# Sums four units behind, long jobs in steps 1, 2, 5 and 6, and turned dtu made in step 7

### What does this kernel compute?

```python
# first block: layer norm, q/k/v, softmax(q) over features, softmax(k) over time
att = einsum('bnhd,bnhl->bhdl', k, v); y = einsum('bnhd,bhdl->bnhl', q, att)
x = x + silu(ln(y) * (1 + scale) + shift) @ W_out + b_out      # scale, shift from silu(emb) @ W_emb
# second block
shift, scale, gate = split(silu(c) @ ada_w.T + ada_b)
xn = ln(x) * (1 + scale) + shift
x_in, z = split(xn @ in_proj_w.T)
u  = silu(causal_conv4(x_in) + conv_b)
dt_r, B, C = split(u @ x_proj_w.T)                              # 64, 16, 16
dt = softplus(dt_r @ dt_proj_w.T + dt_proj_b)
h[t] = h[t-1] * exp(dt[t] * A) + (dt[t] * u[t]) * B[t]          # 1024 channels x 16 states
y[t] = sum_over_states(h[t] * C[t]) + u[t] * D_param
out = x + gate * ((y * silu(z)) @ out_proj_w.T)
```

### What was edited?

- TensorE sums each unit four units behind the scan (three before). A tile's long jobs are run by halves in steps 1, 2, 5 and 6 (before in steps 0 to 3). T is run in step 7, and ScalarE copies it in step 0 of the next tile (before step 1). The jobs are renumbered, so they meet other banks. Z jobs are copied out in steps 4 and 7, output jobs added in steps 4 and 7.
- dtu in PSUM is no longer a product on VectorE: ScalarE copies it there from the SBUF product that GpSimd makes anyway. ScalarE also copies the spread gate.
- GpSimd takes the low part of w_inx after the four roots of the second normalisation, and makes the diagonals of B later, the second after its first product with C.
- The products of the condition with w_ada and w_gate are spread otherwise over VectorE's stages.

```diff
--- before.py
+++ after.py
@@ -39,7 +39,7 @@
     TURNED = (1, 5)
     ON_DVE = tuple(k for k in range(UN) if k not in TURNED)
     ND, NP_ = len(ON_DVE), len(TURNED)
-    LAG = 3
+    LAG = 4
     assert (TT, DT, CT, XP) == (4, 4, 8, 96)
 
 
@@ -181,12 +181,14 @@
 
         FIRST = ["P", "Z0", "T0", "D1", "Z1"]
         LONG = [[], ["Z2"], ["Z3"], ["Z4", "Z5"], ["Z6", "Z7"], ["A0", "A1"], ["A2", "A3"], ["M2", "M3"]]
-        Y_AT, T_AT, D_AT, LAST_O = 4, 6, 7, ["B0", "B1"]
-
-        def short(c):
-            return ([f"Y{c - 1}"] if c else []) + ([f"T{c + 1}"] if c + 1 < CT else []) + ([f"D{c + 2}"] if c + 2 < CT else [])
-
-        number = {n: k for k, n in enumerate(FIRST + [n for c in range(CT) for n in LONG[c] + short(c)] + LAST_O)}
+        LONG_AT = {1: (0, 0), 2: (0, 1), 5: (1, 0), 6: (1, 1)}
+        Y_AT, T_AT, D_AT, LAST_O = 4, 7, 7, ["B0", "B1"]
+
+        def jobs(c):
+            return (LONG[c][:1] + ([f"Y{c - 1}"] if c else []) + LONG[c][1:]
+                    + ([f"T{c + 1}"] if c + 1 < CT else []) + ([f"D{c + 2}"] if c + 2 < CT else []))
+
+        number = {n: k for k, n in enumerate(FIRST + [n for c in range(CT) for n in jobs(c)] + LAST_O)}
         HALF, MIDDLE = 4, 6
 
         SILU_Z = {(1, 6): range(0, 3), (3, 7): range(3, 6), (4, 7): range(6, CT)}
@@ -236,8 +238,8 @@
 
 
         SOFTPLUS_AT, ADD_DT_AT = 2, 3
-        EVACUATE_Z_AT, ADD_O_AT = (4, 6), (3, 5)
-        EVACUATE_T_AT, EVACUATE_Y_AT = 1, 4
+        EVACUATE_Z_AT, ADD_O_AT = (4, 7), (4, 7)
+        EVACUATE_T_AT, EVACUATE_Y_AT = 0, 4
         FINISH_AT, GATE_Y_AT = [6] * (CT - 2) + [5], [7] * (CT - 2) + [5]
         FOLD_AT, COPY_DTU_AT = 1, 4
         LATE_O_AT = (6, 7)
@@ -246,10 +248,10 @@
 
         FIRST_Z_AT, FIRST_D_AT = (1, 3), 2
         P_BEHIND = [[], [], [], [], [], [0], [1, 2], [3, 4, 5, 6, 7]]
-        GATE_BEHIND = [[0, 1], [], [], [2, 3]]
+        GATE_BEHIND = [[], [], [], [0], [1], [2], [3], []]
         gate_in = [S["wgate_in"]] * 2
         EMB_BEFORE_K = 4
-        ADA_BEHIND_V, ADA_BEHIND_Y = [[], [0], [1], [2]], [3, 4, 5, 6, 7]
+        ADA_BEHIND_V, ADA_BEHIND_Y, ADA_BEHIND_X = [[], [0], [1], [2, 3]], [4, 5], [6, 7]
         block = ctx.enter_context(nc.Block())
 
         @block.sync
@@ -557,13 +559,14 @@
                         run("Z1", range(DT))
                     if u >= LAG:
                         reduce(u - LAG)
-                    if k // 2 < len(LONG[c]):
-                        name = LONG[c][k // 2]
+                    if k in LONG_AT and LONG_AT[k][0] < len(LONG[c]):
+                        i, part = LONG_AT[k]
+                        name = LONG[c][i]
                         half = products(name) // 2
-                        run(name, range(half * (k % 2), half * (k % 2 + 1)))
+                        run(name, range(half * part, half * (part + 1)))
                     if k == Y_AT and c:
                         run(f"Y{c - 1}", [0])
-                    if k == T_AT + (c == 0) and c + 1 < CT:
+                    if k == T_AT and c + 1 < CT:
                         run(f"T{c + 1}", [0])
                     if k == D_AT and c + 2 < CT:
                         run(f"D{c + 2}", [0])
@@ -573,11 +576,12 @@
                         for o in range(HALF, MIDDLE):
                             late_o(t, o)
 
+            reduce(LAST - 3)
             reduce(LAST - 2)
             turn_last()
-            for t in (0, 1):
-                late_o(t, MIDDLE)
+            late_o(0, MIDDLE)
             reduce(LAST - 1)
+            late_o(1, MIDDLE)
             pe.wait_ge(S["bx_done"], dve_products(LAST))
             late_o(2, MIDDLE)
             late_o(3, MIDDLE)
@@ -655,6 +659,13 @@
                     conv_silu(j - 1)
             conv_silu(CT - 1)
 
+            def spread_dtu(c):
+
+                act.wait_ge(S["dtu_copied"], c + 1)
+                if c:
+                    act.wait_ge(S["bx_done"], c * ND)
+                act.activation(dtu, dtu_sb, ACT.Identity).then_inc(S["dtu_done"], 1)
+
             def evacuate(name, out):
                 act.wait_ge(*is_filled(name))
                 src = bank_of(name)[0:out.shape[0], :]
@@ -670,7 +681,6 @@
                     act.activation(sp[c % 2], bank_of(name), ACT.Abs, bias=column("dt_b", c)).then_inc(S["dt_abs"], 1)
                 elif part == 1:
                     if c >= DTS:
-                        act.wait_ge(S["dtu_done"], c - DTS + 1)
                         act.wait_ge(S["dtu_copied"], c - DTS + 1)
                         act.wait_ge(S["a_ready"], (c - DTS + 1) * UN)
                     act.activation(dt[:, c % DTS, :], bank_of(name), ACT.Relu, bias=column("dt_b", c)).then_inc(is_evacuated(name)[0], 1)
@@ -716,6 +726,12 @@
                     e.then_inc(S["a_ready"], 1)
                     if u == 0:
                         evacuate("T0", dtuT[:, 0, :])
+                        act.wait_ge(S["gate_mm"], 1)
+                        act.activation(gate_bc, gate_bank, ACT.Identity).then_inc(S["gate_sb"], 1)
+                        act.wait_ge(S["gate_sb"], 1)
+                        spread_dtu(0)
+                    if k == UN - 1 and c < CT - 1:
+                        spread_dtu(c + 1)
                     if u in FIRST_Z_AT:
                         j = FIRST_Z_AT.index(u)
                         evacuate(f"Z{j}", sz[:, j, :])
@@ -856,9 +872,6 @@
             for m in ADA_BEHIND_Y:
                 matvec(adav, w_ada, m, ada_in, S["ada_done"])
 
-            dve.wait_ge(S["ada_done"], 2 * DT)
-            columns(adav, adav[:, DT:], adav[:, 0:DT], scale1, shift1, "b_ada", "g1", "b1", 1)
-
             def xmT_parts(half):
                 for m in range(DT):
                     dve.wait_ge(S["xmT_done"], DT * half + m + 1)
@@ -876,12 +889,13 @@
                 if t % 2:
                     normalise(2, xh, x_sb, t - 1, S["xh_done"])
                     normalise(2, xh, x_sb, t, S["xh_done"])
-                for m in GATE_BEHIND[t]:
-                    matvec(gatev, w_gate, m, gate_in, S["gate_col"])
+                if t == 0:
+                    for m in ADA_BEHIND_X:
+                        matvec(adav, w_ada, m, ada_in, S["ada_done"])
+                    dve.wait_ge(S["ada_done"], 2 * DT)
+                    columns(adav, adav[:, DT:], adav[:, 0:DT], scale1, shift1, "b_ada", "g1", "b1", 1)
                 if t == 2:
                     xmT_parts(0)
-            dve.wait_ge(S["gate_col"], DT)
-            dve.tensor_tensor(gatev[:, :], gatev[:, :], cols[:, col["b_gate"]:col["b_gate"] + DT], ALU.add).then_inc(S["gate_done"], 1)
             xmT_parts(1)
 
             for j in range(CT):
@@ -891,17 +905,13 @@
                     dve.scalar_tensor_tensor(u[:, s:T], bankA[:, j % 4, 0:T - s], column("conv_w", 4 * j + 3 - s), u[:, s:T],
                                              ALU.mult, ALU.add).then_inc(S["conv_tap"], 1)
                     dve.wait_ge(S["conv_tap"], 3 * j + s)
+                for m in GATE_BEHIND[j]:
+                    matvec(gatev, w_gate, m, gate_in, S["gate_col"])
+            dve.wait_ge(S["gate_col"], DT)
+            dve.tensor_tensor(gatev[:, :], gatev[:, :], cols[:, col["b_gate"]:col["b_gate"] + DT], ALU.add).then_inc(S["gate_done"], 1)
             dve.wait_ge(*is_filled("P"))
             dve.tensor_copy(xd[0:XP, :], bank_of("P")[0:XP, :]).then_inc(is_evacuated("P")[0], 1)
 
-
-            def make_dtu(c):
-                dve.wait_ge(S["dt_done"], c + 1)
-                if c:
-                    dve.wait_ge(S["bx_done"], c * ND)
-                else:
-                    dve.wait_ge(S["gate_sb"], 1)
-                dve.tensor_tensor(dtu, dt[:, c % DTS, :], uy[:, c, :], ALU.mult).then_inc(S["dtu_done"], 1)
 
             def times_b(u):
 
@@ -953,8 +963,6 @@
                     if c and k in ADD_O_AT:
                         for name in [n for n in LONG[c] if n[0] in "AM"][ADD_O_AT.index(k):][:1]:
                             add_o(name)
-                    if k == UN - 1 and c < CT - 1:
-                        make_dtu(c + 1)
                     coming = next_on_dve(u)
                     if u and coming <= LAST and made < coming and coming // UN <= (u + 1) // UN:
                         times_b(coming)
@@ -970,10 +978,6 @@
                             dve.wait_ge(S["reduced"], u - WR + 1)
                         decay_of, put_in = turned_decay, slot[u % SLOTS]
                     dve.tensor_tensor_scan(flat(work[u % WR]), flat(decay_of), flat(put_in), 0.0, ALU.mult, ALU.add).then_inc(S["scanned"], 1)
-                    if u == 0:
-                        dve.wait_ge(S["gate_mm"], 1)
-                        dve.tensor_copy(gate_bc, gate_bank).then_inc(S["gate_sb"], 1)
-                        make_dtu(0)
 
             dve.wait_ge(S["scanned"], LAST + 1)
             dve.wait_ge(S["y_done"], CT - 1)
@@ -1031,20 +1035,28 @@
                 pool.wait_ge(S["q_rec"], t + 1)
                 q = q_sb[:, t, :].rearrange("p (h e) -> p h e", h=HEADS)
```

(16 more changed lines are left out.)

### What does the profiler show before the change?

One profiled execution on the slowest core, in us unless ns is written; L12 is line 12 of the kernel. 1 busy time (PEld: TensorE's weight loads), 2 busy tenths in 40 slices (PEclk: granted clock), 3 DMA queues, 4 the chain that ended last, 5 costly groups with the idle time before them and its releaser, 6 DMA issues.

```text
span 376.2 us, 4175 instructions; the slowest of 8 cores (364.0 to 376.2 us)
## 1 busy us (share of the span) xinstructions
PE 314.5 (84%) x1486; PEld 232.0 (62%) x1486; DVE 322.0 (86%) x331; ACT 185.0 (49%) x348; POOL 233.9 (62%) x135
## 2 busy tenths in 40 slices
PE   6999998599989998877877858958949939929896
PEld 2888888444887535365565647647737727727652
DVE  6679964996669449998999999998999999999996
ACT  3623857242045252555775654585585445443420
POOL 3294447511000033688798998988989879879760
PEclk9988888768868866885985996996997987988999
DMA  7999998800000078770000000000000000000003
GB/s 210 321 338 208 339 341 250 283 0 0 3 0 2 10 230 262 217 293 1 0 2 0 0 1 2 0 0 2 0 0 3 0 0 2 0 1 2 0 0 113
DMA packets 6342, 32.31 MB, mean 86 GB/s; under 512 B 721, under 2 KB 849, under 8 KB 4274
## 3 DMA queue, kind: packets, MB, share of 16 engines
q1 hardware_dynamic: 6176, 31.92, 27.0%
q10 hardware_dynamic: 146, 0.13, 0.1%
HBM read 30.93 MB, written 1.11 MB: 85 GB/s over the span
## 4 chain that ended last, share of the span: by engine, by line
PE 48%; DVE 24%; issue 14%; DMA 5%; ACT 5%; POOL 2%; SPq 1%; DVEq 0%; POOLq 0%; ACTq 0%
DVE arena L972 13%; PE bankA L414 5%; PE bankA L520 5%; DVE arena L921 5%; PE bankB L370 5%; PE bankA L329 4%; PE bankB L535 4%; DMA arena<-bc_d 4%; PE bankB L455 3%; PE bankB L438 2%; PE bankB L329 2%; PE bankA L323 2%; PE bankB L507 2%; PE bankA L470 2%; PE bankB L359 1%
## 5 line engine op out<-in xcount | busy, mean ns | idle before, releaser
L1074 POOL TENSOR_TENSOR arena<-arena 128x1024 f32<-128x1024 f32 x63 | 151.2, 2401 | 36.6 <-DVE arena L972 36.6
L972 DVE TENSOR_TENSOR_SCAN arena<-bankA,arena 128x1024 f32<-128x1024 f32 x48 | 109.3, 2280 | 0.2
L715 ACT ACTIVATE bankA<-arena,neg_a 128x511 f32<-128x511 f32 x96 | 62.1, 680 | 69.2 <-DVE arena L972 66.8
L535 PEld LDWEIGHTS bankB<-ident,arena 128*128 128x128 f32 x496 | 61.7, 151 | 18.0 <-issue 9.4
L535 PE MATMUL bankB<-ident,arena 128*128 128x128 f32 x496 | 68.3, 288 | 4.9 <-ACT arena L726 4.6
L520 PE MATMUL bankA<-arena 128*128 128x128 f32 x256 | 46.2, 355 | 28.3 <-DVE arena L972 18.1
L520 PEld LDWEIGHTS bankA<-arena 128*128 128x128 f32 x256 | 43.3, 262 | 38.5 <-issue 22.3
L921 DVE TENSOR_TENSOR arena<-bankB,arena 128x1024 f32<-128x1024 f32 x47 | 56.8, 1208 | 1.5 <-DMA arena<-bc_d 0.6
L972 DVE TENSOR_TENSOR_SCAN arena<-decay,bankA 128x1024 f32<-128x1024 f32 x16 | 36.5, 2280 | 7.2 <-issue 7.2
L768 DVE SCALAR_TENSOR_TENSOR arena<-arena 128x1024 f32<-128x1024 f32 x20 | 29.9, 1529 | 2.5 <-issue 2.5
L455 PE MATMUL bankB<-arena,w_inz 128*128 128x512 f32 x64 | 31.7, 625 | 0.0
(11 more groups left out here) (159 smaller groups left out, 506.4 us busy)
## 6 DMA issues: line engine op xcount, KB each, us to landing
arena<-bc_d SPq DMA_DIRECT2D x14, 512.0 KB, 15.3
arena<-in_w_emb SPq DMA_DIRECT2D x4, 1024.0 KB, 20.7
arena<-in_w_ada SPq DMA_DIRECT2D x4, 1024.0 KB, 31.3
w_inx<-in_w_inx SPq DMA_DIRECT2D x1, 2048.0 KB, 16.3
arena<-in_w_gate SPq DMA_DIRECT2D x1, 2048.0 KB, 11.0
w_inz<-in_w_inz SPq DMA_DIRECT2D x1, 2048.0 KB, 16.4
arena<-in_w_out SPq DMA_DIRECT2D x1, 2048.0 KB, 9.4
arena<-in_x SPq DMA_DIRECT2D x4, 256.0 KB, 4.2
```

The source lines that it names most:

```text
L535: mm = pe.matmul(ybank[:, t * P:(t + 1) * P], work[u % WR][:, n, t * P:(t + 1) * P], ident[:, :], is_transpose=True, start=(k == 0 and n = ...
L715: e = act.activation(decay_of[:, n, 1:T], dt[:, c % DTS, 1:T], ACT.Exp, scale=neg_a[:, s:s + 1])
L972: dve.tensor_tensor_scan(flat(work[u % WR]), flat(decay_of), flat(put_in), 0.0, ALU.mult, ALU.add).then_inc(S["scanned"], 1)
L1074: pool.tensor_tensor(work[u % WR], work[u % WR], c_bc[:, NU * k:NU * (k + 1), :], ALU.mult).then_inc(S["hc_done"], 1)
```

### How fast was the old version?

| | before |
|---|---|
| time, median of 3 runs (lowest to highest) | 380.44 us (378.84 to 381.59) |
| the profiled execution's own time | 377.96 us |
| its span, slowest core (all cores) | 376.2 us (364.0 to 376.2) |
| TensorE matmuls busy | 314.5 us (84%) |
| VectorE busy | 322.0 us (86%) |
| ScalarE busy | 185.0 us (49%) |
| GpSimd busy | 233.9 us (62%) |
| VectorE, 48 scans and 16 scans of turned products, mean | 2280 ns |
| GpSimd, 63 products with C, mean | 2401 ns |
| VectorE busy from 212 to 240 us | 27.21 of 28.00 us |

### Did it help?

The edit cost 0.62% of the run time.

The changed kernel took 383.25 us (median of 11 runs, 381.90 to 388.83), the kernel before 380.71 us (median of 11 runs). The ratio is 1.0062, with a 95% interval from 1.0035 to 1.0088: slower by 0.6%, about 2.4 us. Disturbed executions, with a die at a lower clock, are left out of all ratios, so a median of a few runs can lie a little off its ratio.

What follows compares the result with a forecast made beforehand. VectorE was taken to bound the scan loop, and one chain through TensorE, broken by VectorE, the part ahead of it. Terms -3.4 - 2.5 - 1.2 + 3.2 summed to -3.9 us; the forecast was 376.0 us, range 370 to 381.

Steps and rivals of the forecast that it cites:

- front -3.4: Ahead of the loop: two tiny VectorE operations fall from 2.37 and 2.27 to some 0.2 us each, saving 3.4 us.
- dtu off VectorE in tiles 2, 5 and 6 -2.5: Loop: VectorE drops the dtu product, 0.82 us per tile; ScalarE's replacement is hidden in these three tiles, saving 2.5 us.
- fewer late turned products in tiles 3 and 4 -1.2: Loop: ScalarE's step 7 is crowded there, so only the removed wait for late turned products counts, 1.2 us together.
- end +3.2: After the loop: one more sum and an output job awaiting step 7's addition move the last sums' turning back about 3.2 us.
- Tile 1, where the prediction gave nothing: Loop, tile 1: with a SiLU in step 6, taking the dtu product off VectorE gives nothing.
- the loads of B set the pace: Loop, tile 0: it is paced by the loads of B; no gain was counted there.
- how the kernel could end slower, at 383.5 us: Whole kernel: ScalarE stalls 1.5 us in each of tiles 1, 3, 4, end costs 3.2 us, front gives nothing; slower 0.09.

### Why was the prediction wrong?

It forecast 376.0 us, 370 to 381, from four terms: front -3.4, dtu off VectorE in tiles 2, 5 and 6 -2.5, fewer late turned products in tiles 3 and 4 -1.2, end +3.2. They add up to -3.9 us, which from 380.44 us gives 376.5; the last half us has no term. The time rose by 2.4 us to 383.25 us, 6.3 us from the sum. Of these, by the runs, 3.1 us lie in TensorE's rearranged loop with its end, 2.2 us in dtu, which was to save 2.5 us and saved 0.3, and 1.0 us in the front.

**The main cause of the slower time: the jobs of the last channel tile.** M2 and M3 are the two output jobs that TensorE runs there. With only these put back to steps 0 to 3 and their additions to steps 3 and 5, the kernel took 378.13 us, ratio 0.9946, against 1.0062 for the changed kernel: 1.2%, 4.4 us (some 1.5 us either way), more than the whole loss. In the changed kernel the addition of M3 stands in step 7 behind the last scan but one; the last output job needs M3's bank, and two sums, a copy, the turning back and the last sum stand behind that job on TensorE. From the last scan's start to the end it took 17.5 us instead of 14.4. The prediction foresaw that the last output job waits for the late addition, and named one more sum behind the last step as a second cause; it gave the two 3.2 us, and in the profile the end grew by 3.1. The extra sum costs 0.2 us by itself, and 0.9 us behind the late job (with sums three behind and all else as changed the end took 16.6 us). The term missed the tile ahead of the end.

**The last tile ahead of the end, 0.9 us, was not foreseen.** It took 20.7 us instead of 19.8, and 19.8 again with the last tile's jobs put back. The turned product of step 5 in the timeline of TensorE, first in the kernel with these jobs put back (core 2):

```profile
351.18 2.02 PE L525 MATMUL bankA<-arena 128*128 128x128 f32 x16 [1.84 <-DVE arena L985]
```

And in the changed kernel (core 5), with the turning of Y6, the summed result of tile 6:

```profile
351.14 3.58 PE L522 MATMUL bankA<-arena 128*128 128x128 f32 x16 [2.80 <-DVE arena L980]
...
355.43 0.60 PE L315 MATMUL bankB<-ident,arena 128*128 128x128 f32 x4
```

With no long job in step 3 TensorE stood idle for 2.80 us, not 1.84, and its granted clock was 0.51 through the product: the windows of the changed kernel, where the column behind the engines' busy times is the granted clock, show it.

```profile
349.00:351.10 2.10, 0.00 (x0) 0.00 (x0) 2.10 (x2) 1.75 (x4) 1.38 (x2) 0.98 0.00 0
351.10:354.50 3.40, 3.36 (x16) 3.39 (x17) 3.40 (x3) 0.00 (x0) 2.32 (x1) 0.51 0.00 0
354.50:356.00 1.50, 1.50 (x16) 1.50 (x16) 0.40 (x1) 1.07 (x2) 1.02 (x1) 1.00 0.00 0
```

That is the lower level, 1.2 GHz; the other kernel's product ran at a granted clock of 1.00, 2.4 GHz. All cores agree: 2.75 to 2.90 us of idle time and 3.49 to 3.64 us for the product in the changed kernel, 1.62 to 1.84 us and 2.02 us in the other. The turning of Y6 stands behind the product and came at 355.43, and VectorE waited 1.2 us for it, against 0.2 us.

**The front (-3.4): the chain was right, the size was not.** GpSimd's subtraction for the low part of w_inx was moved away from two small operations of VectorE. These fell from 2.37 and 2.27 us to 0.17 and 0.16, and VectorE's last offset of the second normalisation did start 2.8 us earlier (71.18 us against 73.93). But the subtraction had only moved, and beside it stand now four products of the condition on VectorE, three of them 3.2 to 3.4 us long (timeline of the changed kernel):

```profile
71.11 12.22 POOL L1040 TENSOR_TENSOR winx_lo<-w_inx,winx_hi 128x1024 fp32r<-128x1024 f32 x4
...
71.31 3.23 DVE L784 SCALAR_TENSOR_TENSOR arena<-arena 128x1024 f32<-128x1024 f32 x1
74.47 3.36 DVE L784 SCALAR_TENSOR_TENSOR arena<-arena 128x1024 f32<-128x1024 f32 x1
...
79.50 1.62 DVE L784 SCALAR_TENSOR_TENSOR arena<-arena 128x1024 f32<-128x1024 f32 x1
...
81.06 3.35 DVE L784 SCALAR_TENSOR_TENSOR arena<-arena 128x1024 f32<-128x1024 f32 x1
...
87.33 0.75 PE L339 MATMUL bankB<-ident,arena 128*128 128x128 f32 x4 [1.49 <-DVE arena L778]
```

Before, a product took 1.22 us there. TensorE now waited 1.49 us for the rows of the next normalisation, and VectorE's copy of P, which starts the loads of B and C, came at 132.1 us on average, against 133.4 on the four cores of before with the same clock: 1.3 us. With the subtraction alone put back to its old place the copy came 1.6 us later than in the changed kernel, and the kernel took 384.23 us, 1.4 us more by the ratios. The front in total, with dtu and TensorE's loop as before, gave 2.4 us (379.07 us, ratio 0.9937, interval 0.9889 to 0.9986). The rest, 1.0 us, belongs to the other changes of the front, and no run tells them apart.

**dtu off VectorE (-2.5): right in its tiles, lost in others.** dtu in PSUM is now a copy on ScalarE instead of a product on VectorE. Tiles 2, 5 and 6, where the prediction counted 0.8 us each, shortened by 0.8, 1.1 and 0.8 us. The step that failed is that the copy costs nothing in the other tiles. Tile 1, where the prediction gave nothing, lengthened by 0.6 us (on each core VectorE waits 1.3 us there for ScalarE's copy of dtu, which stands behind the SiLU of step 6), and in tile 0 VectorE now waits for GpSimd's product and ScalarE's copy:

```profile
169.49 1.26 POOL L1072 TENSOR_TENSOR arena<-arena 128x512 f32<-128x512 f32 x1
...
170.78 0.60 ACT L667 ACTIVATE bankB<-arena 128x512 f32<-128x512 f32 x1 [3.73 <-POOL arena L1072]
...
171.48 1.22 DVE L931 TENSOR_TENSOR arena<-bankB,arena 128x1024 f32<-128x1024 f32 x1 [2.54 <-ACT bankB L667]
```

Ahead of that the loads of B set the pace, as the prediction said, so that what the freed VectorE gained in steps 0 and 1 was waited out (its products with B wait 7.0 us for loads in the changed kernel, 0.6 before). With TensorE's loop as before the kernel took 378.09 us (ratio 0.9929) with dtu on ScalarE and 379.07 us (0.9937) with dtu on VectorE: 0.3 us saved by the ratios, some 2.3 us either way, so the forecast 2.5 us lies at the edge.

**Tiles 3 and 4 (-1.2): wrong.** Together they took 55.9 us instead of 55.1. The first reason is ScalarE's copy of dtu in step 7. It stands ahead of table loads and a SiLU, and the next decays, the copy of the turned dtu and TensorE's turned product follow one upon another: with TensorE's loop as before the two tiles took 54.9 us with dtu on VectorE and 56.6 us with dtu on ScalarE. The second is the copy of Z5, one of the z projection's two jobs in tile 3. It is now in step 7 too and waits for the job of step 6, 2.36 to 2.39 us on the cores 1, 3, 4 and 5 and 0.74 to 0.75 us on the others, and these four cores lost 1.6 us more. Core 5:

```profile
250.92 0.60 ACT L672 ACTIVATE arena<-bankB 128x512 f32<-128x512 f32 x1 [2.39 <-PE bankB L457]
...
251.60 1.28 ACT L756 ACT_TABLE_LOAD   x1
...
254.40 1.28 ACT L757 ACT_TABLE_LOAD   x1
255.69 1.30 ACT L725 ACTIVATE bankA<-arena,neg_a 128x511 f32<-128x511 f32 x2
256.93 0.58 ACT L672 ACTIVATE arena<-bankB 128x512 f32<-128x512 f32 x1
257.03 2.29 DVE L980 TENSOR_TENSOR_SCAN arena<-bankA,arena 128x1024 f32<-128x1024 f32 x1 [2.57 <-ACT bankA L725]
...
261.43 2.29 DVE L980 TENSOR_TENSOR_SCAN arena<-decay,bankA 128x1024 f32<-128x1024 f32 x1 [2.12 <-PE bankA L522]
```

The prediction had seen the added copies on ScalarE but put them at nothing beyond the gain that it gave up, and had not seen that the copy of Z5 waits for the job of step 6. With the SiLU moved from step 7 of tile 3 to step 2 of tile 4 the stretch fell from 28.9 to 25.0 us and the next rose from 27.0 to 31.2, and the kernel took 382.29 us.

The sum by runs: the front about -2.4 us, dtu on ScalarE -0.3 (not told from zero), TensorE's rearranged loop +5.1, of which 4.4 are the last tile's jobs. Of the prediction's terms for the loop and the end, -3.7 + 3.2, the runs show -0.3 + 5.1. The remaining 0.7 us of the rearranged loop is less than the uncertainty of the runs. The prediction also described how the kernel could end slower, at 383.5 us: by stalls of 1.5 us in each of tiles 1, 3 and 4, an end of 3.2 us and a front without gain. That time is nearly the measured one, but by luck: the front did gain 2.4 us, tile 1 lost 0.6 us, and these terms with the savings of the forecast (4.5 + 3.2 - 2.5 - 1.2) add up to 384.4 us.

### What carries over to other kernels?

A schedule that suits the steady tiles of a loop has to be looked at again for the last one: there each job placed late has a chain of dependent jobs behind it and no next tile to hide it. A job bank freed by another engine's late step blocks everything behind it on an engine that works in order, so ask for each move which bank's reader now comes later. And when an operation that slows its neighbour is moved, look at who its new neighbours are.

### What did the runs show of the hardware?

While GpSimd subtracted from one SBUF tensor another, VectorE's operations with two SBUF inputs took 2.37 and 2.27 us (0.16 to 0.17 without it), three of four products of 128x1024 took 3.23 to 3.36 us and the fourth 1.62 (1.22 without it), and GpSimd's four took 12.22 instead of 9.30 us: both pay. The Trainium skill, page "SBUF — State Buffer", section "Who interferes with whom", states that a VectorE instruction with two SBUF inputs contends with a GpSimd instruction that reads SBUF. The same page, section "Summary: rules for kernel authors", states that of such a pair the second to issue blocks until the first finishes. The traces agree, down to the operations of 128x8 and 128x4, which last about as long as one GpSimd operation (2.3 us, from 9.30 us for four).

TensorE's granted clock fell to the lower level, 1.2 GHz (0.51), when it had been idle for 2.80 us ahead of the turned product of the last tile; after 1.84 us it stayed at 2.4 GHz (1.00). The same 16 matmuls took 3.58 and 2.02 us. The length of the idle time alone does not decide it: on core 5 of the kernel with TensorE's loop as before a turned product came after 1.72 us of idle time (at 222.00) and took 3.75 us at a granted clock of 0.50, and on core 3 of the changed kernel one came after 2.30 us (at 307.12) and took 2.02 us at 1.00.
